# Gated cross-attention block: single-element parameters, quantization through bytes, column sums on TensorE

### What does this kernel compute?

```python
def fake_quant(x, scale, zp):
    q = clip(round(x / scale + zp), 0, 255)
    return (q - zp) * scale
x1 = x + tanh(g_xattn) * (fake_quant(layernorm(x), s1, z1) @ fake_quant(ctx, s2, z2))
xf = layernorm(x1)
gate = softmax(xf @ W_gate.T);  thr = sigmoid(xf @ W_thr + b_thr) * 0.125
w = max(gate - thr, 0);  w = w / sum(w)          # sum 0 is taken as 1
moe = einsum('nd,erd->ner', xf, A_w) weighted by w, times B_w, * 2
out = x1 + tanh(g_ffn) * (xf @ W_base.T + b_base + moe)
```

### Which lines change?

The seven parameters are fetched as one element each into a row (all from ScalarE's queue), spread over the partitions by two matmuls with a row of ones, and copied to `prm` by VectorE. ScalarE's affine operations write 8-bit unsigned integers, and VectorE turns them into centred bf16 in one operation; a ctx slot of the ring is free once ScalarE has read it. In batch 0 both halves' column sums are accumulated on TensorE, chunk by chunk between the products; batch 1 keeps the sums on Pool. The fp32 `work` ring is down to two buffers, used by the second layer norm alone.

```diff
-            load_x(0)
-            load_x(1)
-            for i, p in enumerate((x1_scale, x2_scale)):
-                sp.dma_start(prm[:, 2 * i:2 * i + 1], p.rearrange("(a d) -> a d", a=1).to_broadcast([P, 1])
-                             ).then_inc(s_scales, 16)
-            for t in range(2, MT):
+            for t in range(MT):
                 load_x(t)
-            for i, p in enumerate((g_x, g_f, b_thr)):
-                sp.dma_start(prm[:, 4 + i:5 + i], p.rearrange("(a d) -> a d", a=1).to_broadcast([P, 1])
-                             ).then_inc(s_param, 16)
...
                     if old[0] == "ctx":
-                        sp.wait_ge(q2_ready, old[1] + 1)
+                        sp.wait_ge(ctx_affine, old[1] + 1)
...
             for m in range(MT):
                 ln_coefs(0, m)
-            for c in range(CPH):
-                sum_k(c)
             add_columns(0)
...
-            for i, p in enumerate((x1_zp, x2_zp)):
-                act.dma_start(prm[:, 2 * i + 1:2 * i + 2], p.rearrange("(a d) -> a d", a=1).to_broadcast([P, 1])
-                              ).then_inc(s_scales, 16)
+            for i, p in enumerate((x1_scale, x1_zp, x2_scale, x2_zp)):
+                act.dma_start(prow[:, i:i + 1], p.rearrange("(a d) -> a d", a=1)).then_inc(s_scales, 16)
+            for i, p in enumerate((g_x, g_f, b_thr)):
+                act.dma_start(prow[:, 4 + i:5 + i], p.rearrange("(a d) -> a d", a=1)).then_inc(s_param, 16)
...
-                nc.scalar.activation(w, xs[:, t, :], ACT.Identity, bias=cf[:, 0, t, 4:5],
+                nc.scalar.activation(q1u[:, t % 2, :], xs[:, t, :], ACT.Identity, bias=cf[:, 0, t, 4:5],
                                      scale=cf[:, 0, t, 3:4]).then_inc(q1_affine, 1)
...
-                nc.scalar.activation(s, s, ACT.Identity, bias=Z2, scale=R2).then_inc(ctx_affine, 1)
+                if c >= NU:
+                    act.wait_ge(q2_ready, c - NU + 1)
+                nc.scalar.activation(q2u[:, c % NU, :], s, ACT.Identity, bias=Z2, scale=R2).then_inc(ctx_affine, 1)
...
-                link(nc.vector.tensor_scalar(q, w, ROUND, ROUND + CENTRE, ALU.add, ALU.subtract))
-                nc.vector.tensor_scalar(q, q, QMAX - CENTRE, -CENTRE, ALU.min, ALU.max).then_inc(q1_ready, 1)
+                nc.vector.tensor_scalar(q1[:, t % 2, :], q1u[:, t % 2, :], -CENTRE, None, ALU.add).then_inc(q1_ready, 1)
...
-                link(nc.vector.tensor_scalar(q, s.rearrange("p (k n) -> p k n", k=2),
-                                             ROUND, ROUND + CENTRE, ALU.add, ALU.subtract))
-                nc.vector.tensor_scalar(q, q, QMAX - CENTRE, -CENTRE, ALU.min, ALU.max).then_inc(q2_ready, 1)
+                nc.vector.tensor_scalar(q, q2u[:, c % NU, :].rearrange("p (k n) -> p k n", k=2),
+                                        -CENTRE, None, ALU.add).then_inc(q2_ready, 1)
...
             ln_moments(0, 0)
-            dve.wait_ge(s_scales, 4 * 16)
+            dve.wait_ge(scales_spread, 1)
+            link(nc.vector.tensor_copy(prm[:, 0:4], bank[1][:, 256:260]))
             nc.vector.reciprocal(R1, S1).then_inc(s_recip, 1)
             nc.vector.reciprocal(R2, S2).then_inc(s_recip, 1)
+            dve.wait_ge(params_spread, 1)
+            nc.vector.tensor_copy(prm[:, 4:7], bank[2][:, 0:3]).then_inc(s_prm, 2)
             for t in range(1, MT):
                 ln_moments(0, t)
...
# first_half, and the same in second_half for every chunk
+                    if b == 0 and k2:
+                        column_step(0, k2)
...
+            def column_step(h, k2):
+
+                pb = flip_bank(("cols", 0, h)) if k2 == 0 else bank[flip_bank_of["cols", 0, h]]
+                for k in (2 * k2, 2 * k2 + 1):
+                    ins = mm(pb[:, :], ones_b[:, :], q2[:, k, h * H:(h + 1) * H], start=(k == 0), stop=(k == KT - 1))
+                if k2 == CPH - 1:
+                    ins.then_inc(flipped, 1)
...
+            pe.wait_ge(ones_ready, 1)
+            pe.wait_ge(s_scales, 4 * 16)
+            mm(bank[1][:, 256:260], ones_row[:, :], prow[:, 0:4], start=True, stop=True).then_inc(scales_spread, 1)
+            pe.wait_ge(s_param, 3 * 16)
+            mm(bank[2][:, 0:3], ones_row[:, :], prow[:, 4:7], start=True, stop=True).then_inc(params_spread, 1)
...
-            first_half(0, {0: lambda: row_sums(0)})
-            second_half(0, {0: lambda: (column_sums(0, 0), column_sums(0, 1)),
-                            1: lambda: flip_early(0, 4),
+            first_half(0, {0: lambda: (row_sums(0), column_step(0, 0))})
+            second_half(0, {1: lambda: flip_early(0, 4),
                             2: lambda: flip_early(4, 7)})
```

More of the change, by code:

```diff
@@ L21 @@
 FP16 = mybir.dt.float16
+U8 = mybir.dt.uint8
 ALU = mybir.AluOpType
@@ L26 @@
 P = 128
-ROUND = 12582912.0
-QMAX = 255.0
 CENTRE = 128.0
@@ L57, in gated_block @@
     NS = 6
-    NW = 3
+    NW = 2
+    NU = 3
     A1_AFTER = 3
@@ L116, in gated_block @@
     own_col_adds = [(0, 0, 0), (0, 1, 0)]
-    works = [("q", t) for t in range(MT)] + [("n", 0), ("n", 1), ("n", 2), ("q", MT), ("q", MT + 1), ("n", 3)]
-    works += [("q", MT + 2), ("q", MT + 3)] + [("n", t) for t in range(MT, T)]
-    work_no = {key: n for n, key in enumerate(works)}
     es = ExitStack()
@@ L134, in gated_block @@
         work = sb("work", [P, NW, D])
+        q1u = sb("q1u", [P, 2, D], U8)
+        q2u = sb("q2u", [P, NU, 2 * H], U8)
         q1 = sb("q1", [P, 2, D], BF16)
@@ L155, in gated_block @@
         con = sb("con", [P, 16])
-        st = sb("st", [P, 2, T, 2, 6])
+        st = sb("st", [P, T, 2, 6])
         mv = sb("mv", [P, 2, T, 2])
@@ L164, in gated_block @@
         S1, Z1, S2, Z2, GX, GF, BT_ = [prm[:, i:i + 1] for i in range(7)]
+        prow = rt[0:1, :]
+        ones_row = gt[0:1, :, :].rearrange("p a b -> p (a b)")
         (R1, R2, TGX, TGF, SS, CA, D1, D1C, RROW, BROW, NBT, Z1D, D2) = [con[:, i:i + 1] for i in range(13)]
@@ L170, in gated_block @@
         s_bias = sem("s_bias")
+        ones_ready = sem("ones_ready")
+        scales_spread = sem("scales_spread")
+        params_spread = sem("params_spread")
+        s_prm = sem("s_prm")
         x_loaded = [sem(f"x_loaded{t}") for t in range(T)]
@@ L315, in link @@
                 pool.wait_ge(pool_step, n_step[0])
+            nc.gpsimd.memset(ones_row[:, :], 1.0).then_inc(ones_ready, 1)
             link(nc.gpsimd.memset(idf[:, :], 0.0))
@@ L373, in add_bias @@
                 nc.gpsimd.tensor_tensor(xs[:, t, :], xs[:, t, :], tb[:, :], ALU.add).then_inc(xb_ready, 1)
-            pool.wait_ge(s_scales, 4 * 16)
             pool.wait_ge(s_recip, 1)
@@ L406, in _ @@
         def _(act):
-            for i, p in enumerate((x1_zp, x2_zp)):
-                act.dma_start(prm[:, 2 * i + 1:2 * i + 2], p.rearrange("(a d) -> a d", a=1).to_broadcast([P, 1])
-                              ).then_inc(s_scales, 16)
[L411 to L420, removed]
+            for i, p in enumerate((x1_scale, x1_zp, x2_scale, x2_zp)):
+                act.dma_start(prow[:, i:i + 1], p.rearrange("(a d) -> a d", a=1)).then_inc(s_scales, 16)
+            for i, p in enumerate((g_x, g_f, b_thr)):
+                act.dma_start(prow[:, 4 + i:5 + i], p.rearrange("(a d) -> a d", a=1)).then_inc(s_param, 16)
             def affine_q1(t):
-                w = work_free(("q", t))
+                if t >= 2:
+                    act.wait_ge(q1_ready, t - 1)
                 act.wait_ge(coefs[0], t + 1)
-                nc.scalar.activation(w, xs[:, t, :], ACT.Identity, bias=cf[:, 0, t, 4:5],
+                nc.scalar.activation(q1u[:, t % 2, :], xs[:, t, :], ACT.Identity, bias=cf[:, 0, t, 4:5],
                                      scale=cf[:, 0, t, 3:4]).then_inc(q1_affine, 1)
@@ L467, in normalise @@
             def normalise(t):
-                w = work_free(("n", t))
+                if t >= NW:
+                    act.wait_ge(flipped, flip_no["ln", t - NW, 1] + 1)
+                w = work[:, t % NW, :]
                 act.wait_ge(coefs[1], t + 1)
@@ L489, in _ @@
             copy_q1T(1)
-            act.wait_ge(s_param, 3 * 16)
+            act.wait_ge(s_prm, 2)
             nc.scalar.activation(TGX, GX, ACT.Tanh).then_inc(s_tanh, 1)
@@ L574, in half_stats @@
                         dve.wait_ge(cols_added, col_adds.index((b, h, m)) + 1)
-                nc.vector.bn_stats(st[:, i, t, h, :], xs[:, t, h * H:(h + 1) * H]).then_inc(dve_step, 1)
+                nc.vector.bn_stats(st[:, t, h, :], xs[:, t, h * H:(h + 1) * H]).then_inc(dve_step, 1)
                 n_step[0] += 1
@@ L581, in ln_moments @@
                 dve.wait_ge(dve_step, n_step[0])
-                nc.vector.bn_aggr(mv[:, i, t, :], st[:, i, t, :, :].rearrange("p a b -> p (a b)")).then_inc(moments[i], 1)
+                nc.vector.bn_aggr(mv[:, i, t, :], st[:, t, :, :].rearrange("p a b -> p (a b)")).then_inc(moments[i], 1)
             def round_q1(t):
                 dve.wait_ge(q1_affine, t + 1)
```

(21 more changed lines are left out.)

### What does the profiler show before the change?

One profiled execution on the slowest core, in us unless ns is written; L12 is line 12 of the kernel. 1 busy time (PEld: TensorE's weight loads), 2 busy tenths in 40 slices (PEclk: granted clock), 3 DMA queues, 4 the chain that ended last, 5 costly groups with the idle time before them and its releaser, 6 DMA issues.

```text
span 202.3 us, 3050 instructions
## 1 busy us (share of the span) xinstructions
PE 176.5 (87%) x1131; PEld 153.6 (76%) x1131; DVE 126.6 (63%) x268; ACT 85.5 (42%) x126; POOL 89.6 (44%) x127
## 2 busy tenths in 40 slices
PE   0072897989999899999997699999999999999992
PEld 0071752456889899999964247999999999999992
DVE  0594989998967977797999725562713503503303
ACT  2049992448495758487563011602420420400300
POOL 2185375477200568583776978528320310310310
PEclk9999699999999999999999999999999999999999
DMA  4759492999879000057002000000202002002002
GB/s 130 281 214 392 132 298 76 296 402 410 277 255 268 11 0 0 0 112 280 28 0 107 0 0 3 0 0 0 104 3 104 0 0 107 0 0 105 3 0 104
DMA packets 10464, 22.78 MB, mean 113 GB/s; under 512 B 1737, under 2 KB 3145, under 8 KB 10450
## 3 DMA queue, kind: packets, MB, share of 16 engines
q1 hardware_dynamic: 10162, 22.59, 32.2%
q10 hardware_dynamic: 288, 0.00, 0.1%
HBM read 18.39 MB, written 4.19 MB: 112 GB/s over the span
## 4 chain that ended last, share of the span: by engine, by line
PE 59%; DVE 20%; issue 6%; POOL 5%; ACT 4%; DMA 3%; SPq 1%; DVEq 0%; POOLq 0%
PE bank L914 15%; PE bank L915 15%; PE bank L916 15%; DVE q L602 6%; PE bank L807 3%; DMA prm<-in_L_xattn_x_scale_dram 3%; PE bank L902 3%; POOL colacc L356 3%; DVE WTl L631 2%; DVE q L604 2%; DVE st L575 2%; PE bank L935 2%; DVE xs L667 2%; PE bank L937 1%; DVE xs L617 1%
## 5 line engine op out<-in xcount | busy, mean ns | idle before, releaser
L914 PE MATMUL bank<-WTh,lnTh 128*128 128x388 f32 (+1 forms) x192 | 67.4, 351 | 0.0
L915 PE MATMUL bank<-WTl,lnTh 128*128 128x388 f32 (+1 forms) x192 | 65.2, 339 | 0.0
L916 PE MATMUL bank<-WTh,lnTl 128*128 128x388 f32 (+1 forms) x192 | 65.1, 339 | 0.0
L373 POOL TENSOR_TENSOR xs<-xs,tb 128x1024 f32<-128x1024 f32 x8 | 19.2, 2406 | 44.6 <-ACT xs L438 44.6
L914 PEld LDWEIGHTS bank<-WTh,lnTh 128*128 128x128 f32 x192 | 36.1, 188 | 0.7 <-DVE lnTl L631 0.2
L915 PEld LDWEIGHTS bank<-WTl,lnTh 128*128 128x128 f32 x192 | 36.2, 188 | 0.0
L916 PEld LDWEIGHTS bank<-WTh,lnTl 128*128 128x128 f32 x192 | 36.1, 188 | 0.0
L807 PE MATMUL bank<-q,q1T 128*128 128x512 bf16 x128 | 30.0, 382 | 2.2 <-DVE q L604 1.2
L356 POOL TENSOR_TENSOR colacc<-colacc,q 128x512 f16<-128x512 f16 x18 | 22.9, 1272 | 8.6 <-DVE q L604 7.8
L667 DVE SCALAR_TENSOR_TENSOR xs<-bank,con,xs 128x250 f32<-128x250 f32 (+2 forms) x24 | 12.6, 568 | 21.9 <-PE bank L937 16.3
L807 PEld LDWEIGHTS bank<-q,q1T 128*128 128x128 bf16 x128 | 12.0, 99 | 17.4 <-DVE q L604 3.1
(11 more groups left out here) (87 smaller groups left out, 244.7 us busy)
## 6 DMA issues: line engine op xcount, KB each, us to landing
ring<-in_ctx_dram SPq DMA_DIRECT2D x16, 512.0 KB, 5.8
xs<-in_x_dram SPq DMA_DIRECT2D x8, 512.0 KB, 7.8
ring<-in_L_ffn_W_base_dram SPq DMA_DIRECT2D x8, 512.0 KB, 6.3
out_dram<-xs SPq DMA_DIRECT2D x7, 512.0 KB, 2.7
tb<-in_L_ffn_b_base_dram SPq DMA_DIRECT2D x1, 512.0 KB, 5.6
ring<-in_L_ffn_A_w_dram SPq DMA_DIRECT2D x1, 512.0 KB, 4.8
ring<-in_L_ffn_B_w_dram SPq DMA_DIRECT2D x1, 512.0 KB, 6.3
out_dram<-xs SPq DMA_DIRECT2D x1, 194.0 KB, 2.2
```

Of the source, the lines that this page charges most:

```text
L373: nc.gpsimd.tensor_tensor(xs[:, t, :], xs[:, t, :], tb[:, :], ALU.add).then_inc(xb_ready, 1)
L914: mm(o, hi, WTh[:, k, a:b], start=(k == 0), stop=False, skip_group_check=True)
L915: mm(o, hi, WTl[:, k, a:b], start=False, stop=False, skip_group_check=True)
L916: ins = mm(o, lo, WTh[:, k, a:b], start=False, stop=(k == KT - 1), skip_group_check=True)
```

### How fast was the old version?

| | before |
|---|---|
| median of 3 runs | 203.62 us |
| the profiled execution's own time | 204.13 us |
| its span | 202.3 us |
| TensorE busy | 176.5 us (87%) |
| VectorE busy | 126.6 us (63%) |
| ScalarE busy | 85.5 us (42%) |
| Pool busy | 89.6 us (44%) |
| mean granted clock | 0.991 |

### Faster or slower?

New time over old: 0.9684, so faster.

The whole change took 197.01 us (median of 4 runs, 196.59 to 197.90) against 203.67 us before: a ratio of 0.9684, 95% interval 0.9647 to 0.9720. That is 6.7 us, twice the 3.3 us forecast, and outside the range that was given. The profiled execution took 197.13 us with a span of 195.1 us. That of the kernel before took 204.13 us, some 0.5 us above its median, with a span of 202.3 us; so the two spans differ by 7.2 us and the medians by 6.7.

What follows compares the result with a forecast made beforehand. TensorE was taken to run almost without a gap from about 60 us, fed before that by ScalarE, VectorE and Pool. Gains of 1.3 + 1.2 + 0.8 = 3.3 us gave 203.6 - 3.3 = 200.3 us, range 198.3 to 202.4.

Steps and rivals of the forecast that it cites:

- TensorE is nearly gapless from 60 us on: Whole kernel: nearly all that can be won lies before about 60 us, and in one wait inside batch 1.
- The start gives 1.3 us: Kernel start, tile 0: single-element parameters land sooner, winning 1.3 us of VectorE's 1.87 us wait for the broadcast scales.
- Batch 0's rounding ends 3 us earlier: Batch 0's chunks: rounding without Pool ends about 3 us earlier; VectorE's second column addition comes 1.2 us earlier beyond the start's gain.
- In batch 1 a rounding shorter by 0.8 us: Batch 1: TensorE's 1.93 us wait for Pool's last sums, which follow the rounding, shortens by 0.8 us.
- Slow reading of bytes: Both batches' chunks: VectorE reads bytes at 2.2 us an operation, giving 205.5 us; slower by over 0.3% had chance 0.08.
- The range: Whole kernel's time: from 198.3 us with all of the 3 us kept to 202.4 us with the start's gain alone.

### Why was the prediction wrong?

The main cause of the measured 6.7 us is that each rounding is one VectorE operation and no longer two. With only the bytes put into the kernel before, it took 197.2 us, 6.3 us less; with nothing but the second operation left out, in fp32 and with buffers and ring as before, 196.9 us. The bytes matter for the time only because they make the clip unnecessary: their width, the earlier release of ring slots, the parameters and the column sums are not needed for the gain. The prediction took off one such operation at one wait, and looked for the rest of the gain in the parameters and in batch 0's column sums.

- *TensorE is nearly gapless from 60 us on, so the gain lies before that and in batch 1.* Right: of the 7.2 us by which the profiled spans differ, 4.35 us were won by then, 2.8 in batch 1, nothing behind it.
- *The start gives 1.3 us, from the earlier scales.* This step failed. TensorE's transposes of row tile 3, the last work ahead of batch 0's product, came 3.3 us earlier. The new loading of the parameters alone moved them by 0.8 us and the end by 0.8 us, and on top of the bytes it gave 0.6 us: less than was counted for it. The step counted the wait for the scales and put at nothing the rounding between ScalarE's first ctx chunk and the transposes: four operations on VectorE's chain before and two after, one of the four stretched from 0.43 to 1.25 us beside Pool. With only the bytes the transposes of row tile 3 came 2.5 us earlier, some 0.4 us of which was an earlier landing of the scales in that run.
- *Batch 0's rounding ends 3 us earlier, but TensorE's additional column matmuls keep the second column sum late, and 1.2 us show at VectorE's second column addition.* What the trace shows agrees in path and about in size: the rounding ended at 29.8 us for 36.6, the addition came at 36.35 for 40.70, 4.35 us, of which 3.3 are the start's, so 1.05 us beyond it. The reason given was only half right, as the column sums did not have to leave Pool for this. With only the second operation left out and the sums still on Pool, the rounding ended at 32.1 us and the addition came at 36.2 us, 1.9 us earlier beyond that kernel's start. With the column sums moved alone the kernel took 202.2 us, 1.3 us less; taken back out of the whole change they left 196.6 us against 197.0. A freer VectorE and a busier TensorE about cancel once rounding is short.
- *In batch 1 a rounding shorter by 0.8 us shortens one wait, of 1.93 us, by 0.8 us.* This step failed too, by what it left out. The price was right, as each of batch 1's last six chunks took VectorE 0.77 us less, and the wait did shrink by 1.0 us, to 0.93; but the whole of batch 1 gave 2.8 us. The step looked at one wait. VectorE ran late over a row of chunks, so it was also late with the output part of tile 2 and held the product's banks for 1.01 us, and late for a row transpose by 0.46 us. Both of these waits went; with the gaps around them the three places gave 1.0, 1.2 and 0.6 us. From the row transposes ahead of the product to the second column sum, every kernel with two rounding operations took 14.2 us and every kernel with one took 11.4 us, whatever its parameters and column sums.
- *Slow reading of bytes could turn it round.* It did not occur: 0.69 us for bytes as for fp32.
- *The range.* All of the 3 us kept gives 203.6 - 1.3 - 3 - 0.8 = 198.5 us, where 198.3 was given, and slow bytes give 203.6 + 2 = 205.6 us, where 205.5 was given. The measured 197.0 us lies below either lower end.

The common fault: the removed operation was counted only where a wait already named rounding or Pool, while it stood on VectorE's chain in three places (the start, batch 0's chunks, batch 1), in all of them at least in part beside Pool. The Trainium skill, "VectorE: DVE Perf Modes", section "Rules for kernel authors", advises to minimise the number of operations in a chain; the runs agree: leaving out 24 operations of 0.43 us each alone (10.3 us) took 6.6 us off the time.

Still open: whether batch 0's column sums on TensorE cost anything beside the one-operation rounding. Two pairs of kernels say so by their medians, 0.5 and 0.35 us, and in both the intervals overlap. How much of batch 1's 2.8 us is Pool slowing the second operation, and how much the operation itself, was not tested either, as every kernel kept batch 1's sums on Pool. That the remaining wait of 0.93 us is Pool's own work is read from the trace (Pool adds without a gap before it) and was not tested.

### What carries over to other kernels?

When an operation disappears from an engine that runs a fixed order, price it at what it takes among its neighbours, not alone, and follow it to every instruction behind it on that engine, also where no wait names it: an output step queued after it can hold the banks that the next product needs. Where several parts of a change relieve the same engine, do not add their gains: the largest one may leave the others nothing, and each is to be tested on top of it. Before a byte format is built for speed, try the kernel with the operation it saves simply left out: here that alone showed the full gain.

### What did the runs show of the hardware?

- VectorE's 128x1024 bf16 to bf16 operation took 0.43 us with Pool idle and about 1.26 us in four of seven cases in batch 1 beside Pool's 128x512 fp16 additions; with a byte or an fp32 source the operation took 0.69 us alone and, four in a row beside them, 1.29 us each (5.17/4), at most 1.67 us in a single case. In these rows the slowdown adds about a microsecond at most, so the shorter operation pays more in proportion.
- A uint8 source cost VectorE what an fp32 source did (0.69 us), and ScalarE wrote 128x1024 bytes in 1.24 us, as it wrote fp32 (1.23 us).
- Single-element loads from one queue, issued at the same times, let the first matmul that waits for them start at 5.44, 6.54 and 7.03 us in three kernels with the same loads in front (one profiled execution each): here a 4-byte parameter was not a fixed cost while 2 MB of rows were being loaded beside it.
- The load of row tile 0 was issued at 0.72 us in every kernel. VectorE could start on the tile at 5.4 to 5.6 us in the five kernels with broadcast parameters, and at 4.1 to 4.2 us in the three with single elements, where it then waited for the scales.
